# Three feed-forward weight loads placed between groups of experts instead of behind the last expert

## The edit

SyncE's one loop over the groups of four experts becomes four loops, over groups 1 to 5, 6 to 8, 9 to 11 and 12 to 15. Behind the first, second and third loop it issues the load of `w1`, of `w2`, and of `w3` (in two transfers); behind the fourth, nothing. The wait for `passes` goes ahead of the first loop.

```diff
-            with sp.Fori(1, E // RING) as i:
-                for k in range(RING):
-                    n = i * RING + k
-                    sp.wait_ge(M["t_mm"], n - RING + 1)
-                    load_tokens(n, k)
-                    sp.wait_ge(M["y_mm"], n - RING + 1)
-                    load_weights(n, n, k)
+            def load_ternary(piece):
+                full_rows = FF // P * P
+                if piece < 2:
+                    sp.dma_start(w12_raw[:, piece], d[f"w{piece + 1}"].rearrange("(c p) n -> p c n", p=P)).then_inc(W["ld"], 16)
+                elif piece == 2:
+                    sp.dma_start(w3[:, 0:FC - 1, :], d["w3"][0:full_rows].rearrange("(c p) n -> p c n", p=P)).then_inc(W["ld"], 16)
+                    sp.dma_start(w3[0:FF - full_rows, FC - 1, :], d["w3"][full_rows:]).then_inc(W["ld"], 16)
+
             sp.wait_ge(R["passes"], 1)
-            for w in range(2):
-                sp.dma_start(w12_raw[:, w], d[f"w{w + 1}"].rearrange("(c p) n -> p c n", p=P)).then_inc(W["ld"], 16)
-            full_rows = FF // P * P
-            sp.dma_start(w3[:, 0:FC - 1, :], d["w3"][0:full_rows].rearrange("(c p) n -> p c n", p=P)).then_inc(W["ld"], 16)
-            sp.dma_start(w3[0:FF - full_rows, FC - 1, :], d["w3"][full_rows:]).then_inc(W["ld"], 16)
+            for piece, (lo, hi) in enumerate(((1, 6), (6, 9), (9, 12), (12, E // RING))):
+                with sp.Fori(lo, hi) as i:
+                    for k in range(RING):
+                        n = i * RING + k
+                        sp.wait_ge(M["t_mm"], n - RING + 1)
+                        load_tokens(n, k)
+                        sp.wait_ge(M["y_mm"], n - RING + 1)
+                        load_weights(n, n, k)
+                load_ternary(piece)
```

## What the kernel has to compute

```python
def _L0_ffn_ref(hidden_states, gate_weight, gate_up_proj, down_proj, similarity):
    ...
    xs = x[tok]                       # tokens sorted by expert
    gu = lax.ragged_dot(xs, jnp.swapaxes(gate_up_proj, 1, 2), group_sizes)
    gate, up = jnp.split(gu, 2, axis=-1)
    hact = jax.nn.silu(gate) * up
    y = lax.ragged_dot(hact, jnp.swapaxes(down_proj, 1, 2), group_sizes)
    ...
def _L1_ffn_ref(x, w1, w2, w3):
    def _quantize(w):
        gamma = jnp.mean(jnp.abs(w))
        return jnp.clip(jnp.round(w / (gamma + EPS)), -1.0, 1.0)
    ...
    x1 = _bitlinear(x, w1)
    x2 = _bitlinear(x, w2)
    hidden = jax.nn.sigmoid(x1) * x2
    return _bitlinear(hidden, w3)
x = x + jnp.tanh(g_xattn[0]) * _L0_xattn_ref(...)
x = x + jnp.tanh(g_ffn[0]) * _L0_ffn_ref(...)
x = x + jnp.tanh(g_xattn[1]) * _L1_xattn_ref(...)
x = x + jnp.tanh(g_ffn[1]) * _L1_ffn_ref(...)
```

## Baseline

| what | value |
|---|---|
| time, median of 3 runs | 814.22 us (810.17 to 818.06) |
| the profiled execution's own time | 816.69 us |
| its span in the trace | 814.9 us |
| mean granted TensorE clock | 0.867 of full speed |
| TensorE busy | 631.3 us (77%) |
| VectorE busy | 507.4 us (62%) |
| GpSimd busy | 172.1 us (21%) |
| 400 to 487 us (experts): TensorE busy, DMA share, rate | 84.92 us of 87, 0.87, 260 GB/s |
| 487 to 502 us (last experts, ternary loads): TensorE busy, DMA share, rate | 8.30 us of 15, 0.81, 262 GB/s |
| 502 to 600 us (gathers): TensorE busy, GpSimd busy | 27.64 us and 70.90 us of 98 |

### Its profile

The page is one execution under the profiler, slowest core; times in us unless marked ns, Lnnn a source line. Parts: engine busy times, 40 slices in busy tenths (PEclk is TensorE's granted clock), DMA queues, the critical chain, the costliest instruction groups (busy, mean ns, idle before and its releaser), DMA issues.

```text
span 814.9 us, 11882 instructions
## 1 busy us (share of the span) xinstructions
PE 631.3 (77%) x3858; PEld 378.9 (46%) x3862; DVE 507.4 (62%) x1270; ACT 236.7 (29%) x357; POOL 172.1 (21%) x197
## 2 busy tenths in 40 slices
PE   3768678999986577999999993033448889898998
PEld 3343123454443345888888882022223334344555
DVE  5579887889776532455555556466887667653521
ACT  2233116556651033111111110011012645577210
POOL 3063200000077771000000001877720000000000
PEclk9989558999998599999999997555566889899999
DMA  7429396768322479688888885235610444400000
GB/s 205 137 93 179 96 234 130 188 145 258 106 91 102 169 243 293 184 253 256 265 261 262 257 260 174 84 97 156 155 51 21 59 60 66 54 2 1 1 26 27
DMA packets 100587, 116.15 MB, mean 143 GB/s; under 512 B 11480, under 2 KB 91452, under 8 KB 99004
## 3 DMA queue, kind: packets, MB, share of 16 engines
q1 hardware_dynamic: 81084, 86.18, 41.4%
q0 software_dynamic: 6144, 16.79, 6.9%
q10 hardware_dynamic: 13312, 12.59, 4.8%
HBM read 71.19 MB, written 44.04 MB: 141 GB/s over the span
## 4 chain that ended last, share of the span: by engine, by line
PE 41%; DMA 16%; DVE 13%; SPq 10%; issue 9%; POOL 7%; ACT 2%; POOLq 0%; DVEq 0%; ACTq 0%
DMA arena<-xs_d 7%; PE ps L927 6%; POOL arena L624 6%; PE ps L777 5%; PE ps L742 5%; SPq L384 5%; PE ps L758 5%; DVE r L1485 4%; PE ps L933 4%; PE ps L1059 3%; PE ps L1071 3%; PE ps L920 2%; PE ps L805 2%; DMA arena<-parts_d 2%; DMA arena<-maskb 2%
## 5 line engine op out<-in xcount | busy, mean ns | idle before, releaser
L1485 DVE TENSOR_REDUCE r<-ps 128x1 bf16<-128x257 f32 (+2 forms) x384 | 172.4, 508 | 39.7 <-PE ps L742 37.0
L1155 ACT ACTIVATE arena<-ps 128x1024 f32<-128x1024 f32 x128 | 130.9, 1024 | 115.8 <-PE ps L758 113.9
L742 PE MATMUL ps<-arena 96*128 96x512 bf16 (+1 forms) x256 | 104.2, 456 | 30.7 <-DVE r L1485 18.5
L624 POOL DMA_INDIRECT arena<-ys_d,posi x64 | 70.9, 1108 | 214.8 <-issue 214.8
L607 POOL DMA_INDIRECT xs_d<-xn,posi x64 | 65.7, 1027 | 146.9 <-issue 146.6
L927 PE MATMUL ps<-arena 128*96 128x192 f32 x512 | 96.2, 332 | 0.1
L777 PE MATMUL ps<-arena 128*17 128x256 f32 x1152 | 87.9, 392 | 3.6 <-ACT r L1164 3.5
L758 PE MATMUL ps<-arena 98*128 98x256 bf16 x512 | 83.9, 290 | 2.1 <-DMA arena<-r 2.1
L927 PEld LDWEIGHTS ps<-arena 128*96 128x96 f32 x512 | 79.9, 167 | 0.9 <-issue 0.4
L758 PEld LDWEIGHTS ps<-arena 98*128 98x128 bf16 x512 | 45.6, 103 | 45.2 <-issue 31.0
L933 PE MATMUL ps<-arena 96*96 96x256 f32 x256 | 65.9, 379 | 0.0
(11 more groups left out here) (204 smaller groups left out, 717.8 us busy)
## 6 DMA issues: line engine op xcount, KB each, us to landing
arena<-parts_d SPq DMA_DIRECT2D x96, 128.0 KB, 5.0
xs_d<-xnT SPq DMA_DIRECT2D x12, 1024.0 KB, 9.0
arena<-in_gu SPq DMA_DIRECT2D x64, 192.0 KB, 3.1
arena<-xs_d SPq DMA_DIRECT2D x64, 192.0 KB, 3.8
ys_d<-arena ACTq DMA_DIRECT2D x64, 192.0 KB, 3.9
arena<-parts_d SPq DMA_DIRECT2D x96, 64.0 KB, 5.4
arena<-in_dn SPq DMA_DIRECT2D x64, 96.0 KB, 3.5
parts_d<-arena SPq DMA_DIRECT2D x6, 768.0 KB, 3.7
```

The lines of the kernel that those rows point to most:

```text
L624: pool.indirect_dma_start(yg[:, t % 2, j, :], None, results, bass.IndirectOffsetOnAxis(ap=posi[:, t, j:j + 1], axis=0), bounds_check=resul ...
L742: pe.matmul(ps[:, 4 + m % 2, :], Qst[b % 2][0:rows, h, t * P:(t + 1) * P], Kst[b % 2][0:rows, h, :], start=True, stop=True).then_inc(A["mx ...
L1155: act.activation(probs[:, n % 8].rearrange("p (a t) q -> p a (t q)", a=2), ps[:, 2 * (n % 2):2 * (n % 2) + 2, :], ACT.Exp, scale=SCALE).th ...
L1485: dve.tensor_reduce(negm[:, b % 2, t, seg, h:h + 1], ps[:, 4 + m % 2, lo:hi], AX.X, ALU.max, negate=True).then_inc(A["mx_red"], 1)
```

## Forecast, written ahead of the run

TensorE and the DMA engines, running close together, were taken to bound the experts' loop, and GpSimd's gathers the path after it. 6 us lost and 3.5 gained gave about 2.5 us slower, 816.5 us, range 810 to 823.

## Timing with the edit

Slower: a run takes 2.2% more time than it did.

The kernel after takes 834.11 us (median of 4 runs, 832.66 to 839.71), the one before beside it 816.14 us: a ratio of 1.0218 (95% interval 1.0171 to 1.0266), 18.0 us slower. The forecast was 816.5 us.

The account below looks back on a forecast made before the run.

Parts of the forecast that it names:

- token loads have no slack, and that a piece delays TensorE: Experts' loop: a token load lands just when needed, 3.8 us after issue, so each piece of some 0.7 MB delays TensorE.
- standing ahead of a token load in SyncE's queue: Experts' loop: each of three pieces stands in SyncE's queue ahead of a token load, taking 2.7 to 4.2 us.
- about 2 us lost for each piece, 6 us in all: Experts' loop: each piece takes 2.7 to 4.2 us, perhaps 1 us is won back; 6 us lost over three pieces.
- The dearer case: Experts' loop: a token load is late by a piece's landing, 8.3 us, less 3.8; the kernel takes about 824 us.
- can win little of that back in later steps: Experts' loop: TensorE, with next to no waiting otherwise, regains perhaps 1 us of a piece's delay in later steps.
- The gain at the end, 3.5 us: Loop's end: last result copy, store and first gather about 2 us earlier, plus 1 to 2 us from less overlap.
- The 1 to 2 us more from gathers that overlap the rounding less: After the loop: gathers beside VectorE's rounding take 2.05 us, alone about 1.0; less overlap gains 1 to 2 us.
- 4.5 forecast: After the loop: VectorE's rounding was to start some 4.5 us earlier.
- The other side: Experts' loop: loads fit into the 13% idle DMA time, no token load is late, only the gain stays: 810.5 us.

## Review

### Why the prediction was wrong

The main cause of the 18 us is the wait for data in the experts' loop, where the DMA engines have little room. Each of the three loads, a piece of 0.7 MB, fills them (share 1.05 at 338 GB/s, against 0.89 at 266 just before), so that all loads and stores land some 3 us later, the token load behind the first piece 7.58 us after its issue instead of about 3.8. TensorE waits 3.80 to 4.55 us for such a load and then runs one step at the lower clock. Three such stalls make the experts' loop 185.79 us long; with the same three loads put back behind the last expert it is 166.30 us, and the kernel's time is that of before (ratio 0.9985).

**That token loads have no slack, and that a piece delays TensorE: right. That it does so by standing ahead of a token load in SyncE's queue: not borne out.** The loss had the sign that was forecast. But with the pieces issued from GpSimd's queue instead, none stood in that queue, and the loop was as long (185.95 us).

**The size of a delay, "about 2 us lost for each piece, 6 us in all": this is the step that failed.** It took the piece's own time at 260 GB/s, 2.7 us, up to 4.2 us, and gave 1 us back. Measured are 20.7 us for the three stalls. A step, from one expert's sigmoid to the next one's, mostly takes about 2.6 us; each stall is a long step and the one behind it (8.87 and 3.78, 8.77 and 3.41, 8.12 and 3.33 us), less two such steps. Two things were missed.

- The piece does not only take its turn, it takes it from engines that are nearly full. The load rate rises from 266 to 338 GB/s at most; to take in 0.72 MB by these 72 GB/s alone, without holding anything back, would need about 10 us, an estimate from the rates before and during the stall. Whether the engines or the memory behind them set the 338 GB/s, these runs don't separate. A token load is issued only some 4 us before its use (386.21 us and 389.95 us ahead of the first piece) and takes 3.8 us to land. With each token load issued one step earlier the loop was still 12.2 us longer with the pieces than without (171.68 against 159.48 us), where it had been 19.5; with 14 small pieces in place of three it was 16.2 us longer.
- TensorE's clock was in no term of the sum. Behind a wait of 4.55 us the granted clock was 0.50 and the step's matmuls took 2.77 and 1.92 us instead of 1.47 and 1.03. With TensorE kept busy by useless matmuls through the wait the loop was 7.1 and 7.4 us shorter in two traces. The Trainium skill describes this on its page "TensorE: Matmul & The Clock Gate", section "What's actually happening": the throttled clock is the default, and activity releases it; the trace agrees, with 1.00 ahead of the wait and 0.50 behind it. How much of these 7 us the whole kernel feels stays open, since its time did not follow (836.66 us against 836.18).

The dearer case that the prediction also named, token loads late by 4.5 us each and about 824 us, had the waits right: 12.8 us in all. What it lacked is the slow step behind each. With TensorE kept busy through the waits, the three long steps came to 12.7 us over 2.6 us each, near the 13.5 us of that case. (The prediction's sums also slip by 0.2 us: 2.5 us on top of 814.22 make 816.7, and 3.5 off make 810.7, which decides nothing.)

**That TensorE "can win little of that back in later steps": right.** Behind the first stall the DMA engines fell to a share of 0.33, since the four buffers of the ring were taken and SyncE issued nothing for 8.6 us; their mean share from 385 to 488 us fell from 0.87 to 0.78. The room is there on average, but not where the load needs it.

**The gain at the end, 3.5 us: too large, and about 2 us of it came.** The last result copy no longer waited 2.06 us for a store, and from the last expert's sigmoid to the first gather it took 10.3 us instead of 12.4. The 1 to 2 us more from gathers that overlap the rounding less did not come: first to last gather took 89.10 us against 89.09. Counted from the last sigmoid, the rounding began 3.65 us earlier (4.5 forecast) and the first gather 2.0 us earlier, so against the gathers it moved by only 1.6 us. Four gathers still began beside it, five before, and what little that saved among the first five (0.5 us) is not left at the last one.

**The other side, that the loads fit into the idle 13% of DMA time**, did not come. Even with the loads cut into 14 pieces TensorE waited for a token load behind each of them, 0.46 to 3.60 us, and they still made the kernel 1.6% slower (1.0156, interval 1.0045 to 1.0267).

### What to carry to other kernels

Before a load is moved into a busy loop, read the DMA share there and how long before its use the most urgent load is issued: by these runs it is not enough that the bytes fit into the idle share on average. What the lead leaves over the usual time to landing should cover the time in which the extra bytes can flow beside the rest; that is the reading of these runs, and none had lead enough to show the loss gone. A load behind the loop, where the DMA engines are half idle (share 0.44 from 502 to 600 us before) and GpSimd's gathers set the pace, can be nearly free: here its place at the end cost about 2 us. And a wait of TensorE costs its stage more than its length where the clock falls behind it, so put the clock into the sum.

### What the runs showed that was not expected

Issuing each expert's token load one step earlier, ahead of the weights of the expert before it, with the three matrices behind the last expert as in the kernel before, made the kernel 1.2% faster: 811.17 us, ratio 0.9879 (0.9836 to 0.9923), with the loop at 159.48 us against 166.30. From 400 to 480 us TensorE was busy for 79.89 of 80 us, and its waits for token loads were gone, though the DMA share rose to 0.91 at 274 GB/s. Many waits under 1 us, none of them costly alone, had been worth some 7 us of the loop.

Useless matmuls through the waits kept the clock up and shortened the loop by over 7 us in two traces, and the kernel's median did not move (836.13 and 836.66 us). A stage's gain in a trace is not yet a gain of the kernel.
